# Decoder layer with a mixture of experts: when the experts' weights are loaded and turned

## The edit

The natural weights of experts 2 to 7 are one buffer, `w_rest`, which is placed first in the memory that the state-space stage has used. SyncE loads one expert in each of the six turns of attention's loop, which takes two pairs: gate and up between the pairs, down behind the second; one semaphore counts all of them. TensorE turns expert 4 before the table instead of after it. ScalarE takes all three copies of experts 1 to 3 (before: gate and down of every expert, with up on VectorE). For each tile, `w_now` is issued ahead of the rows, and the wait for the last scattered rows stands behind the first tile's `w_now`.

```diff
+        w_rest = sb("w_rest", [P, NE - 2, 3, FC, P])
+        w_nat += [[w_rest[:, b, k, :, :] for k in range(3)] for b in range(NE - 2)]
         w_all = sb("w_all", [P, 3, NE * F])
-        w_nat += [[sb(f"w_nat{k}{b}", [P, FC, P]) for k in range(3)] for b in range(2, NE)]
...
-            def load_expert(e):
-
-                if e >= 6:
-                    sp.wait_ge(wn_ld[e - 6], 48)
+            def load_weight(e, k):
+
+                src = srcs[k][bass.ds(e, 1), :, :] if not isinstance(e, int) else srcs[k][e:e + 1, :, :]
+                src = src.rearrange("e (c f) d -> f (e c) d" if k < 2 else "e h (c f) -> h (e c) f", c=FC)
+                if isinstance(e, int):
+                    sp.dma_start(w_nat[e][k][:, :, :], src).then_inc(wn_ld[e], 16)
+                else:
+                    sp.dma_start(w_rest[:, bass.ds(e - 2, 1), k, :, :].rearrange("p e c f -> p (e c) f"), src).then_inc(wn_ld[2], 16)
...
+            sp.wait_ge(ln_d, NPAIR)
 
             with sp.Fori(1, NPAIR // 2 - 1) as i:
                 through_dram(i * 2, 0, i)
+                load_weight(i + 1, 0)
+                load_weight(i + 1, 1)
                 through_dram(i * 2 + 1, 1, i)
+                load_weight(i + 1, 2)
...
             hand_over(sp)
-            for e in range(2, NE):
-                load_expert(e)
-
-            for k in range(2):
-                sp.wait_ge(sc_d[k], 16 * 4 * NPAIR // 2)
             sp.wait_ge(tab, TABN)
...
+                sp.dma_start(w_now[q][:, :, :], w_all[:, 0:2, bass.ds(cols[q], F)]).then_inc(xs_ld[q], 16)
+                if isinstance(i, int) and i == 0:
+                    for k in range(2):
+                        sp.wait_ge(sc_d[k], 16 * 4 * NPAIR // 2)
                 at = sp.value_load(tile_row[0:1, bass.ds(i, 1)], min_val=0, max_val=PAD_ROW + (NE - 1) * P)
                 sp.dma_start(xs_in[q][:, :], slots[bass.ds(at, P), :]).then_inc(xs_ld[q], 16)
-                sp.dma_start(w_now[q][:, :, :], w_all[:, 0:2, bass.ds(cols[q], F)]).then_inc(xs_ld[q], 16)
...
-                pe.wait_ge(wn_ld[e % 6], 48 * (e // 6) + 48)
+                pe.wait_ge(wn_ld[min(e, 2)], 48 if e < 2 else 48 * (NE - 2))
...
             for i in range(1, 4):
                 last_half(half, i)
                 turn_expert(i)
+            turn_expert(4)
             turn_table()
-            for e in range(4, NE):
+            for e in range(5, NE):
                 turn_expert(e)
...
             last_half(half, 1)
+            turn_expert(1, (0,))
             last_half(half, 2)
-            turn_expert(1)
+            turn_expert(1, (1, 2))
+            turn_expert(2, (0,))
             last_half(half, 3)
+            turn_expert(2, (1, 2))
+            turn_expert(3, (0, 1, 2))
             nc.scalar.preload_act_table_set("silu_and_others")
-            for e in range(2, NE):
+            for e in range(4, NE):
                 turn_expert(e)
...
             last_half(half, 2)
-            turn_expert(1)
             last_half(half, 3)
...
-            turn_expert(2)
             dve.wait_ge(tab_ps, 1)
             nc.vector.tensor_copy(tile_tab[:, :, :].rearrange("o i t -> o (i t)"), bank[0][0:1, 2 * P:4 * P]).then_inc(tab, 1)
-            for e in range(3, NE):
+            for e in range(4, NE):
                 turn_expert(e)
```

More of the change, by code:

```diff
@@ L298, in build @@
         tab, tab_ps = sem("table_chain"), sem("table_turned")
-        wn_ld = [sem(f"expert_loaded{b}") for b in range(6)]
+        wn_ld = [sem(f"expert_loaded{b}") for b in range(2)] + [sem("other_experts_loaded")]
         wn_tr, wn_taken = sem("wn_tr"), [sem(f"wn_taken{k}") for k in range(3)]
@@ L470, in _ @@
             srcs = [t["L0_ffn_gate_w"], t["L0_ffn_up_w"], t["L0_ffn_down_w"]]
-            def load_expert(e):
-                if e >= 6:
-                    sp.wait_ge(wn_ld[e - 6], 48)
-                for k in range(3):
[L477 to L483, removed]
-                load_expert(e)
+            def load_weight(e, k):
[5 more added lines that the diff above has]
+                    sp.dma_start(w_rest[:, bass.ds(e - 2, 1), k, :, :].rearrange("p e c f -> p (e c) f"), src).then_inc(wn_ld[2], 16)
+            for e in range(2):
+                for k in range(3):
+                    load_weight(e, k)
+            sp.wait_ge(ln_d, NPAIR)
             with sp.Fori(1, NPAIR // 2 - 1) as i:
                 through_dram(i * 2, 0, i)
+                load_weight(i + 1, 0)
+                load_weight(i + 1, 1)
                 through_dram(i * 2 + 1, 1, i)
+                load_weight(i + 1, 2)
             through_dram(NPAIR - 2, 0, NPAIR // 2 - 1)
             through_dram(NPAIR - 1, 1, NPAIR // 2 - 1)
+            assert NPAIR // 2 - 2 == NE - 2
             hand_over(sp)
-            for e in range(2, NE):
-                load_expert(e)
-            for k in range(2):
-                sp.wait_ge(sc_d[k], 16 * 4 * NPAIR // 2)
             sp.wait_ge(tab, TABN)
@@ L1249, in _, with turn_expert @@
             act.wait_ge(c3, C2N)
-            def turn_expert(e):
-                for k in (0, 2):
+            def turn_expert(e, mine=(0, 2)):
+                for k in mine:
                     act.wait_ge(wn_tr, e * 3 + k + 1)
+                    if e == 1 and k == 1:
+                        act.wait_ge(wn_taken[k], 1)
                     nc.scalar.activation(w_all[:, k, e * F:(e + 1) * F], turned[e % 2][k][:, :], ACT.Copy).then_inc(wn_taken[k], 1)
@@ L1584, in turn_expert @@
                 dve.wait_ge(wn_tr, e * 3 + 2)
+                if e == 4:
+                    dve.wait_ge(wn_taken[1], 4)
                 nc.vector.tensor_copy(w_all[:, 1, e * F:(e + 1) * F], turned[e % 2][1][:, :]).then_inc(wn_taken[1], 1)
```

## The program it belongs to

```python
x = layernorm(x + mamba2(x, ...))               # state-space stage: conv, gating, scan
x = layernorm(x + attention(x, ctx, ctx, ...))  # 16 heads of 8, causal
x = layernorm(x + ffn(x, ...))                  # experts

def ffn(x):                                     # E = 8 experts, F = 512, H = 128, top 2
    p = softmax(x @ router_w.T)
    top_w, top_i = top_k(p, 2)
    w = sum(one_hot(top_i, E) * top_w[..., None], axis=1)
    for gw, uw, dw, we in experts:              # gate_w, up_w (F, H); down_w (H, F)
        out += we[:, None] * ((silu(x @ gw.T) * (x @ uw.T)) @ dw.T)
    return out
```

## The kernel as it stood

| | |
|---|---|
| time, median of 3 runs (range) | 713.2 us (707.08 to 713.41) |
| profiled execution, its span | 711.92 us, 710.2 us |
| busy TensorE, VectorE, ScalarE, GpSimd | 635.9, 429.2, 338.8, 275.9 us |
| attention's steady rounds | about 244 to 436 us |
| `hand_over` done, load of expert 2 issued | 443.92 us |
| first product of a tile with its expert | 473.45 us |
| chain that ended last, by engine | PE 75%, DVE 7%, DMA 7%, SPq 5% |

### Profiler output for the unedited kernel

The page is one execution under the profiler, slowest core; times in us unless marked ns, Lnnn a source line. Parts: engine busy times, 40 slices in busy tenths (PEclk is TensorE's granted clock), DMA queues, the critical chain, the costliest instruction groups (busy, mean ns, idle before and its releaser), DMA issues.

```text
span 710.2 us, 21473 instructions
## 1 busy us (share of the span) xinstructions
PE 635.9 (90%) x6952; PEld 573.3 (81%) x6999; DVE 429.2 (60%) x1542; ACT 338.8 (48%) x897; POOL 275.9 (39%) x442
## 2 busy tenths in 40 slices
PE   4999999999687999999999997649999999999953
PEld 4999999998466787777777775549999999999942
DVE  3557777776744778777878875514444444444436
ACT  2355555555153656665665654423333333333317
POOL 8157666665100322233332234503343434334420
PEclk9999999999698999999999999979999999999977
DMA  7999997000686564555654530946666767676545
GB/s 215 194 190 179 179 183 129 0 0 17 156 200 137 133 158 131 152 141 156 158 151 127 136 95 29 292 143 217 225 222 223 248 224 238 226 240 226 189 164 207
DMA packets 136973, 117.67 MB, mean 166 GB/s; under 512 B 44397, under 2 KB 107637, under 8 KB 136933
## 3 DMA queue, kind: packets, MB, share of 16 engines
q1 hardware_dynamic: 131524, 107.97, 59.3%
q0 software_dynamic: 4320, 8.92, 4.3%
q10 hardware_dynamic: 1088, 0.26, 0.2%
HBM read 39.99 MB, written 37.50 MB: 109 GB/s over the span
## 4 chain that ended last, share of the span: by engine, by line
PE 75%; DVE 7%; DMA 7%; SPq 5%; issue 3%; ACT 2%; POOL 0%; DVEq 0%; ACTq 0%; POOLq 0%
PE bank L1025 17%; PE bank L1034 9%; PE bank L764 6%; PE bank L849 4%; PE bank L745 3%; PE bank L872 3%; PE bank L869 3%; PE bank L885 3%; PE bank L846 2%; PE bank L889 2%; PE bank L790 2%; PE bank L801 2%; PE bank L728 2%; SPq L481 2%; DMA stack<-scr 2%
## 5 line engine op out<-in xcount | busy, mean ns | idle before, releaser
L1025 PE MATMUL bank<-xeT,w_now 128*128 128x128 f32 x1136 | 140.4, 277 | 0.0
L1025 PEld LDWEIGHTS bank<-xeT,w_now 128*128 128x128 f32 x1136 | 134.4, 194 | 0.0
L1472 DVE TENSOR_REDUCE mx<-bank 128x4 f32<-128x512 f32 x128 | 86.5, 686 | 48.4 <-PE bank L849 47.1
L1635 DVE TENSOR_TENSOR hid<-sg,bank 128x512 f32<-128x512 f32 x71 | 48.9, 688 | 96.7 <-PE bank L1025 78.3
L335 POOL TENSOR_TENSOR spare_pool<-minus_half 1x1 f32<-1x1 f32 x87 | 15.9, 183 | 222.8 <-DVE y_out L1642 109.7
L1183 ACT ACTIVATE pT<-bank 128x512 f32<-128x512 f32 x128 | 72.4, 592 | 43.3 <-PE bank L872 43.1
L671 POOL DMA_INDIRECT parts<-y_out,part_i x71 | 69.8, 983 | 31.4 <-issue 30.1
L1034 PE MATMUL bank<-w_all,hid 128*128 x568 | 76.6, 278 | 1.9 <-issue 0.9
L1034 PEld LDWEIGHTS bank<-w_all,hid 128*128 128x128 f32 x568 | 69.0, 192 | 4.1 <-issue 3.8
L652 POOL DMA_INDIRECT slots<-row,slot_i x64 | 62.7, 980 | 19.5 <-issue 19.2
L1270 ACT ACTIVATE xeT<-bank 128x128 f32<-128x128 f32 x71 | 19.7, 278 | 104.0 <-PE bank L1006 104.0
(11 more groups left out here) (254 smaller groups left out, 1484.5 us busy)
## 6 DMA issues: line engine op xcount, KB each, us to landing
w_now<-w_all SPq DMA_DIRECT2D x71, 512.0 KB
stack<-scr SPq DMA_DIRECT2D x192, 96.0 KB
slots<-pad_rows SPq DMA_DIRECT2D x8, 2145.0 KB, 31.1
xs_in<-slots SPq DMA_DIRECT2D x71, 65.0 KB
y_in<-parts SPq DMA_DIRECT2D x16, 256.0 KB, 5.2
scr<-qk_part SPq DMA_DIRECT2D x16, 192.0 KB, 2.3
scr<-qk_part SPq DMA_DIRECT2D x32, 96.0 KB, 2.4
x_nat<-in_x_dram SPq DMA_DIRECT2D x8, 256.0 KB, 6.0
```

The source lines that it names most:

```text
L1025: last = pe.matmul(b[:, c * P:(c + 1) * P], w_now[q][:, k, c * P:(c + 1) * P], xeT[q][:, :], start=True, stop=True)
L1472: nc.vector.tensor_reduce(mx[j][:, HG * g:HG * g + HG], bank[2 + g % 2][:, :].rearrange("p (h k) -> p h k", h=HG), AX_X, ALU.max).then_inc ...
L1635: nc.vector.tensor_tensor(hid[q % 2][:, :], sg[q % 2][:, :], bank[2][:, :], ALU.mult).then_inc(m_hid, 1)
```

## Timing with the edit

New time over old: 1.0077, so slower.

The changed kernel takes 715.76 us (median of 20 runs, 711.28 to 723.74) against 711.25 us before (20 runs, 707.08 to 716.38). The ratio is 1.0077, with a 95% interval of 1.0056 to 1.0098: slower by some 5 us (4.5 between the medians, 5.5 by the ratio).

A forecast was written before the change was run, and what follows sets the result against it. It took the wait for expert weights after attention as the bound where the change acts, then TensorE's order of work. Sum: 713.2 - 5.7 saved + 0.5 for late transfers = 708.0 us, range 702.5 to 713.5.

The forecast's parts named there:

- The gain ahead of the stage: Between attention and the first tile's product: removing the expert-weight loads there and reordering takes about 5.7 us off the path.
- three turns behind the table instead of a wait for weights: TensorE after attention: turns of experts 5, 6, 7 follow the table, ending at 460.3 instead of 464.9 us; 4.6 saved.
- a shorter routing chain: VectorE's chain after the table is turned: ends some 0.3 us earlier without the copy of expert 1 in it.
- the first weights issued earlier: Start of the expert stage: the first tile's weights are issued ahead of its rows, 0.8 us gained.
- The cost in attention: Loads of about 4.7 MB moved into attention: 0.5 us charged in all for transfers that run late.
- SyncE's 4.7 us of waiting for each pair: In attention: SyncE waits 61.1 us in 13 pairs for split queries, against three issues in every second pair.
- The rival that the forecast named: In attention: stacks queue behind expert weights in SyncE's queue, 12 pairs lose 1 us each, 719.5 us; no separate chance.

## Review

### Why the prediction was wrong

The forecast was 708.0 us, 702.5 to 713.5: 5.2 us less than the 713.2 us of the three runs that it started from. The kernel took 715.8 us against 711.25 in 20 runs, slower by 0.77%. That lies within the 1% either way to which the forecast gave 0.53, but it is a loss where its sum gives a gain.

**The main cause, which the forecast did not contain.** The change issues each tile's weight copy ahead of its rows. The forecast counted that line for the first tile only, 0.8 us gained, and took the stage of 71 tiles as unchanged. That is the step that failed. With the weights first, the 512 KB copy falls on TensorE's load of five values of the tile table into registers in every round of four tiles; the load grows from 1.53 to 2.16 us (medians) and outlasts the gate and up products that used to hide it, and TensorE stands for about 0.6 us. The stage went from 203.8 to 211.3 us, +7.5. Shown from both sides: with the old order put back in the changed kernel the time was 707.0 us (ratio 0.9933) and the stage 202.6 us, and with only the two lines swapped in the kernel before it was 716.9 us (1.0103), with a stage of 211.5 us. With the copy cut to an eighth the load took 1.65 us and the stage 203.5 us, and with one value less in the load the gap shrank by the same 0.24 us as the load. With the DMA engines nearly idle the load took 1.25 us; of the 0.9 us above that the full copy makes 0.5, and for the other 0.4 the runs do not tell SyncE's own register loads from the traffic that was left.

**The gain ahead of the stage** was forecast at 5.7 us: three turns behind the table instead of a wait for weights (4.6), a shorter routing chain (0.3), the first weights issued earlier (0.8). From the last count to the first product the profile shows 22.9 us before and 17.3 after, 5.6 us saved. The sum held by luck, not each term. The table was turned at 455.98 instead of 455.29 us, 0.7 later, of which 0.5 us is attention's later end: the chain took 0.2 us more, not 0.3 less. From there to the end of the last turn 5.3 us were saved instead of 4.6, as the three turns in a row took 4.09 us and not three times 1.53. From that end to the first product it was 0.6 us instead of 0.8.

**The cost in attention** was charged at 0.5 us. It is about 3 us: TensorE's routing counts, first to last, take 218.7 us on average over five profiles with the loads (216.5 to 221.8) against 215.6 over three without, and 3.2 us lie between the medians of two kernels that differ in the loads alone (707.35 and 704.11 us). The mean DMA share of 0.58 and SyncE's 4.7 us of waiting for each pair said that the weights find room; they do not show how long a small transfer on TensorE's path waits while they pass. The rival that the forecast named, stacks of queries and keys held up by weights, had the right direction; it was given 1 us a pair, 12 us in all. The wait that grew clearly was another, that for the 8 KB of row maxima (0.5 to 1.7 us without the loads, 2.0 to 5.1 with them); but it does not follow the lost time from profile to profile, so how the loads cost attention its 3 us stays open.

So in the two profiles 5.6 us are saved, 3.0 lost in attention and 7.5 in the tile stage: +4.9, against 4.5 between the medians.

### What to carry to other kernels

When a diff swaps two transfers in a loop, count it for every turn of the loop: ask what each of them meets at its new place, above all small loads and transfers that are hidden now with little to spare. Here a producer that came to run early was locked to its consumer, and a load that had reached 2 us in 2 of 16 rounds came to 2.15 us or more in all 16. An idle time that the profile puts down to "issue", at a regular distance, is worth a look at the sequencer's own instructions at that line.

### What the runs showed of the hardware that was not expected

A register load from SBUF is slowed by copies between SBUF buffers. TensorE's load of five values took 1.25 us with the DMA engines nearly idle (share 0.17), 1.65 with the copy cut to 64 KB and SyncE's loads beside it, and 2.16 with the full copy of 512 KB in flight; the fifth value alone was 0.24 us.

SyncE's load of a single value shows it too. Its median was 0.29 us in the changed kernel, where it runs before the packets of the copy begin, and 0.71 us in the kernel before. There the 20 of 71 loads that met next to no packets of the copy took a median of 0.28 us, and the 49 that ran under them 0.82 us. SyncE's load of the expert columns had a median of 0.55 us in the changed kernel and 0.31 with the small copy.
